# Three PSUM banks in turn, instead of two, behind the transposes, query projections and dense products of a grouped attention

### What does this kernel compute?

```
q  = (x @ w_q)  .reshape(b, sq, 4 groups, 4 heads each, 128)
k, v = split(x @ w_kv)                     # 4 groups of 128
scores = einsum('bqgpd,bkgd->bgqpk', q, k) * 128**-0.5      # causal
probs  = softmax(scores)
ctx    = einsum('bgqpk,bkgd->bqgpd', probs, v).reshape(b, sq, 16*128)
out    = einsum('bse,eh->bsh', ctx, w_dense)
```

### What does the change do?

The shared uses go through banks 4, 5 and 3 in turn, and TensorE waits for the use three places before instead of two. Every reader and writer takes its bank from the new helper.

```diff
+        def rt_bank(use):
+            return bank[(4, 5, 3)[at_rt[use] % 3]]
+
         def wait_rt_bank(eng, use):
-            i = at_rt[use] - 2
+            i = at_rt[use] - 3
             if i >= 0:
                 eng.wait_ge(s[{"t": "tp_lo", "q": "qp_lo", "d": "dn_acc"}[RT[i][0]]], count_rt(RT[i]))
...
             def make_q(h, c):
                 use = ("q", h, c)
                 wait_rt_bank(pe, use)
-                products(bank[4 + at_rt[use] % 2], lambda p, k: WQ1[:, p, k, DH * h:DH * (h + 1)],
+                products(rt_bank(use), lambda p, k: WQ1[:, p, k, DH * h:DH * (h + 1)],
...
-                                ins = pe.transpose(bank[4 + at_rt[use] % 2][:, P * b:P * (b + 1)], P1[:, m % 3, HALF * c + P * b:HALF * c + P * (b + 1)], ident)
+                                ins = pe.transpose(rt_bank(use)[:, P * b:P * (b + 1)], P1[:, m % 3, HALF * c + P * b:HALF * c + P * (b + 1)], ident)
```

More of the change, by code:

```diff
@@ L952, in queries_high @@
                 act.wait_ge(s["qp"], 2 * h + c + 1)
-                copy(QH1[:, h % 2, 0, HALF * c:HALF * (c + 1)], bank[4 + at_rt[("q", h, c)] % 2]).then_inc(s["qp_hi"], 1)
+                copy(QH1[:, h % 2, 0, HALF * c:HALF * (c + 1)], rt_bank(("q", h, c))).then_inc(s["qp_hi"], 1)
             def grouped():
@@ L992, in grouped @@
                             nb = min(4, block_of(m) + 1 - 4 * c)
-                            copy(PT1[:, m % 3, 0, HALF * c:HALF * c + P * nb], bank[4 + at_rt[use] % 2][:, 0:P * nb]).then_inc(s["tp_hi"], 1)
+                            copy(PT1[:, m % 3, 0, HALF * c:HALF * c + P * nb], rt_bank(use)[:, 0:P * nb]).then_inc(s["tp_hi"], 1)
                     if 0 <= n < STEPS:
@@ L1376, in dense @@
                     wait_rt_bank(pe, use)
-                    products(bank[4 + at_rt[use] % 2], lambda p, k: WO1[:, p, 2 * b + k, P * (c % 2):P * (c % 2 + 1)],
+                    products(rt_bank(use), lambda p, k: WO1[:, p, 2 * b + k, P * (c % 2):P * (c % 2 + 1)],
                              lambda p, k: CT1[k][:, p, HALF * (c // 2):HALF * (c // 2 + 1)], PASSES3).then_inc(s["dn"], 1)
@@ L1716, in queries_low @@
                 cols = slice(HALF * c, HALF * (c + 1))
-                dve.tensor_tensor(QH1[:, h % 2, 1, cols], bank[4 + at_rt[("q", h, c)] % 2], QH1[:, h % 2, 0, cols], ALU.subtract).then_inc(s["qp_lo"], 1)
+                dve.tensor_tensor(QH1[:, h % 2, 1, cols], rt_bank(("q", h, c)), QH1[:, h % 2, 0, cols], ALU.subtract).then_inc(s["qp_lo"], 1)
             def grouped():
@@ L1750, in accumulate @@
                     acc = ACC1[:, c % 2, HALF * (c // 2):HALF * (c // 2 + 1)]
-                    src = bank[4 + at_rt[use] % 2]
+                    src = rt_bank(use)
                     if b == 0:
@@ L1773, in grouped @@
                             cols = slice(HALF * c, HALF * c + P * nb)
-                            dve.tensor_tensor(PT1[:, m % 3, 1, cols], bank[4 + at_rt[use] % 2][:, 0:P * nb], PT1[:, m % 3, 0, cols], ALU.subtract).then_inc(s["tp_lo"], 1)
+                            dve.tensor_tensor(PT1[:, m % 3, 1, cols], rt_bank(use)[:, 0:P * nb], PT1[:, m % 3, 0, cols], ALU.subtract).then_inc(s["tp_lo"], 1)
                     if n >= 0:
```

### Where does the old version spend its time?

How to read it: one execution, slowest core, us unless ns; L and a number is a source line. 1 busy time by engine, 2 the same in 40 slices (tenths; PEclk the granted TensorE clock), 3 DMA queues, 4 the chain that set the end, 5 groups by cost and what they waited for, 6 DMA issues and landing times.

```text
span 1162.9 us, 20943 instructions
## 1 busy us (share of the span) xinstructions
PE 993.2 (85%) x7768; PEld 663.2 (57%) x7768; DVE 777.1 (67%) x1923; ACT 584.7 (50%) x1172; POOL 401.2 (35%) x261
## 2 busy tenths in 40 slices
PE   1799769888888888889989978889898989888697
PEld 1477612333333333478867746666666667666586
DVE  6846887787888785154587656666766666666654
ACT  1634224656665666643365445454545555455264
POOL 4010140224413440000035045454545455455344
PEclk8799857999999999989989999999999999999999
DMA  7010345315532411022000000000000000000001
GB/s 172 1 73 3 112 116 88 61 48 84 92 61 57 79 30 65 2 73 73 1 37 0 1 1 1 1 2 1 2 1 1 1 1 1 1 2 1 1 1 36
DMA packets 25685, 40.25 MB, mean 35 GB/s; under 512 B 3104, under 2 KB 21152, under 8 KB 23808
## 3 DMA queue, kind: packets, MB, share of 16 engines
q1 hardware_dynamic: 25584, 38.93, 14.3%
HBM read 32.88 MB, written 5.84 MB: 33 GB/s over the span
## 4 chain that ended last, share of the span: by engine, by line
PE 33%; DVE 10%; issue 4%; ACT 3%; POOL 0%; DVEq 0%; POOLq 0%; ACTq 0%
PE bank L1032 12%; PE pair L1367 7%; PE bank L1408 6%; DVE mx L1741 4%; PE bank L1396 4%; PE bank L1124 2%; DVE PT L1774 2%; ACT QH L792 1%; DVE xn L1756 1%; DVE xn L1506 1%; PE bank L1060 1%; ACT PT L792 1%; DVE stats L1496 0%; DVE rec L1766 0%; PE pair L1369 0%
## 5 line engine op out<-in xcount | busy, mean ns | idle before, releaser
L784 POOL TENSOR_SCALAR P<-P,rec 128x1024 f32<-128x1024 f32 (+7 forms) x128 | 220.5, 1724 | 213.4 <-DVE rec L1766 213.3
L908 ACT ACTIVATE PT<-bank 128x512 f32<-128x512 f32 (+2 forms) x320 | 159.6, 554 | 95.5 <-PE bank L1211 67.8
L1637 DVE CUSTOM_DVE_ANT_0 bank<-bank,stripS 128x512 f32<-128x512 f32 (+3 forms) x256 | 147.9, 606 | 31.9 <-PE bank L1184 30.4
L1184 PE MATMUL bank<-KT,QT 96*128 96x512 bf16 (+3 forms) x384 | 124.6, 362 | 32.9 <-DVE MX L1637 21.0
L1396 PE MATMUL bank<-ident,P 128*128 128x128 f32 x576 | 99.1, 281 | 45.9 <-DVE PT L1774 33.7
L1367 PE MATMUL pair<-KH,QH 128*128 128x512 f16 (+3 forms) x576 | 115.4, 328 | 5.6 <-ACT P L974 4.2
L974 ACT ACTIVATE P<-pair,nm 128x1024 f32<-128x1024 f32 (+7 forms) x128 | 95.5, 746 | 43.8 <-DVE nm L1745 43.8
L1408 PE MATMUL bank<-PT,VH 128*128 128x128 f16 x1728 | 117.3, 219 | 0.1
L1195 PE MATMUL bank<-QT,KT 128*128 128x512 bf16 (+3 forms) x384 | 103.0, 333 | 11.1 <-ACT PT L908 8.9
L1408 PEld LDWEIGHTS bank<-PT,VH 128*128 128x128 f16 x1728 | 107.0, 98 | 2.8 <-DVE PT L1774 0.2
L792 ACT ACTIVATE PT<-bank 128x384 f16<-128x384 f32 (+1 forms) x192 | 88.1, 489 | 39.9 <-PE bank L1396 39.1
(11 more groups left out here) (178 smaller groups left out, 1956.5 us busy)
## 6 DMA issues: line engine op xcount, KB each, us to landing
stripS<-band_rows SPq DMA_DIRECT2D x32, 128.0 KB, 2.2
KT<-qk_dram SPq DMA_DIRECT2D x21, 192.0 KB
qk_dram<-parts SPq DMA_DIRECT2D x12, 256.0 KB, 2.2
cprow<-cp SPq DMA_DIRECT2D x9, 256.0 KB, 11.1
stripT<-seq_dram SPq DMA_DIRECT2D x24, 88.0 KB, 9.2
q_raw<-w_gu SPq DMA_DIRECT2D x4, 512.0 KB, 10.7
w_raw<-w_dense SPq DMA_DIRECT2D x2, 1024.0 KB, 6.7
w_raw<-w_q SPq DMA_DIRECT2D x2, 1024.0 KB, 4.9
```

The lines of the kernel that those rows point to most:

```text
L784: pool.tensor_scalar(rows, rows, rec1[:, m % 4:m % 4 + 1], None, ALU.mult).then_inc(s["pn"], 1)
L908: act.activation(PT[:, jb % 2, h0 + hs[0]:h0 + hs[-1] + 1, o:o + ni], src, ACT.Exp).then_inc(s["s2_exp"], 1)
L1184: pe.matmul(ring_bank(use)[:, 0:nj], queries(g)[0:ROWS, h, P * ib:P * (ib + 1)], KT3[0:ROWS, g % 3, h, j0:j0 + nj], start=True, stop=True) ...
L1637: dve.tensor_tensor_reduce(out, out, stripS[:, h, HALF - nj:HALF], 1.0, LOWEST, ALU.add, ALU.max, mx).then_inc(s["s1_max"], 1)
```

### What were the times without the change?

| what | value |
|---|---|
| median time | 1169.88 us (fastest 1167.11) |
| profiled execution: its time, its span | 1164.86 us, 1162.9 us |
| TensorE busy | 993.2 us (85%) |
| VectorE busy | 777.1 us (67%) |
| ScalarE busy | 584.7 us (50%) |
| GpSimd busy | 401.2 us (35%) |
| granted TensorE clock, mean of the span | 0.956 of full speed |
| grouped attention, by its score products (L1367) | 669.6 to about 1088 us |
| chain that ended last: TensorE, VectorE, ScalarE | 33%, 10%, 3% |

### What did the forecast say?

The prediction took TensorE to bound the grouped attention. About 80% of 39.3 us of waits, 32 us, would go from about 1168 us, with nothing given back later: 1136 us, range 1125 to 1153.

### Faster or slower?

The edit saved 3.3% of the run time.

| | before | after |
|---|---|---|
| median time | 1170.9 us (1167.11 to 1171.92, and one execution of 1632.95) | 1131.18 us (1127.7 to 1132.28) |
| ratio after to before, 95% interval | | 0.9666 (0.963 to 0.9702) |
| profiled execution: its time, its span | 1164.86 us, 1162.9 us | 1127.7 us, 1124.9 us |
| first to last transpose of the stage | 678.6 to 1085.6 us: 407.0 us | 678.2 to 1045.9 us: 367.7 us |

The execution of 1632.95 us was a slow one and is left out of the ratio; without it the median before is 1169.88 us. The kernel is 39.7 us faster by the medians, 38.7 us without that execution. Of the 38.0 us between the two profiled spans the stage gives 39.3 us; up to its first transpose 0.4 us go, and 1.7 us come back after its last one (77.3 us to the end before, 79.0 us after).

The account below looks back on a forecast made before the run.

Parts of the forecast that it names:

- TensorE is the limit of the grouped attention, and its idle time stands before the transposes, for banks that VectorE has not emptied: Grouped attention, 128 steps: TensorE busy 62.50 of 70 us, some 45 us idle over the stage, nearly all before transposes.
- Mostly the waits for transposed tiles, less those for projections and dense products: Waits before the transposes: 30.8 us for the probabilities' low parts, 4.5 us for dense sums, 4.0 us for query low parts.
- 39.3 us of idle time can go: TensorE's waits before the transposes for VectorE to empty the two banks, 39.3 us together; about 80%, 32 us, expected to go.
- Some waits come back at the exponential that frees a pair of score banks and at the rows that GpSimd normalises, about a fifth: After a projection, some waits come back at these next limits, so about 80% of the 39.3 us goes.
- A tile is late because VectorE, held behind the projection, takes the maximum first: Around a query projection: VectorE sits 3.43 us, makes the low part, takes the maximum (1.08 us), then empties; TensorE stands 0.54 us.
- Nothing is given back later: After the grouped attention: nothing of the 32 us is given back, because the next layer starts when this stage ends.
- The rival that a denser stage would be granted a lower clock: Grouped attention: clock 0.85 instead of 1.00 makes 375 us of TensorE work 441 us, kernel near 1191 us; slower 0.03.
- The rival that half of the idle time comes back at the pairs of score banks: Grouped attention: the waits merely move to the score pairs and half comes back, kernel near 1150 us; no separate chance given.

### Why was the prediction right, and which term was mis-sized?

The main cause: TensorE no longer waits for the bank that was used two uses before. With three banks kept but that old wait put back, the kernel took 1168.46 us, where the kernel before took 1170.34 us beside it (ratio 1.0001, 0.9977 to 1.0025); without the wait 1131.18 us, 0.9666 times the time before.

- *TensorE is the limit of the grouped attention, and its idle time stands before the transposes, for banks that VectorE has not emptied*: right. That idle time fell from 45.9 to 5.6 us on the profile's rows of matmuls, TensorE's busy time in a middle stretch of 70 us rose from 62.50 to 67.03 us, and the stage, from its first transpose to its last, became 39.3 us shorter.
- *Mostly the waits for transposed tiles, less those for projections and dense products*: right. With the old wait kept behind tiles alone the kernel took 1163.12 us, with it kept behind projections and dense products alone 1144.36 us: 31.9 and 13.2 us over the kernel after.
- *39.3 us of idle time can go*: this is the mis-sized term. It was read from the matmul rows. TensorE's weight loads have rows of their own, and on these the idle time before the transposes was 77.6 us and fell to 17.4 us, so that 60.2 us went. One wait shows the difference: 0.54 us on the matmul row, 0.78 us on the weight-load row, and 0.77 us less from the first transpose to the next product once it was gone.
- *Some waits come back at the exponential that frees a pair of score banks and at the rows that GpSimd normalises, about a fifth*: the right places, too small a share. On the weight-load rows the idle time before the scores grew by 20.0 us, a third of the 60.2 us; waits for the exponential went from 4.6 to 24.4 us there, those for GpSimd's rows from 0.4 to 8.4 us (these are inside the 17.4 us). 60.2 - 20.0 = 40.2 us net against the predicted 32 (80% of 39.3): the two errors pulled against each other, which was luck, and the range held the time. That the stage became shorter by just 39.3 us, the idle time read from the matmul rows, is chance too, since the idle time of those rows fell by only 29.5 us net. The sum also set out from 1168 us, 1.9 us under the median before of 1169.88 us.
- *A tile is late because VectorE, held behind the projection, takes the maximum first*: the timelines show that order both before and after. It was tried by emptying the tiles before the maximum, with two banks. The waits for tiles went from 33.7 to 1.4 us, but the kernel took 1232.08 us, since the later maximum cost TensorE 41.6 us at the exponential and 35.0 us at GpSimd. So that order is no way to the gain. The trace before bears the step out for most of the waits: in 37 of 48, 24.6 of 33.7 us, the tile had been copied for 0.37 to 1.60 us when VectorE took it, coming from a low part or a sum and then the maximum. In the other 11, 9.1 us, VectorE took it 0.03 us after ScalarE's copy, which the prediction did not have. No run isolates the two.
- *Nothing is given back later*: nearly. From the last transpose to the end 77.3 us became 79.0 us; in the last 75 us the granted clock was 0.90 instead of 0.93.
- The rival that a denser stage would be granted a lower clock fell: the granted clock stayed at 1.00 in every full 70 us stretch of the stage but the first, which had 0.98 before and after. The rival that half of the idle time comes back at the pairs of score banks fell: a third did.

The Trainium skill, Perfetto Trace Analysis, section Matmuls, has it that independent matmul groups should rotate through different PSUM banks, so that the emptying of one overlaps the matmuls of the next. This case agrees, and shows that the distance of the wait is what counts: three banks under the two-bank wait gained nothing (ratio 1.0001).

### What carries over to other kernels?

Where one in-order engine empties the banks of several kinds of work, a bank more with the wait moved one use back lets TensorE pass a late one; in this kernel that gave about 39 us of 1170 for no added work, as one bank of a score pair was never used by the steps on that pair. Look at the idle time of the weight loads too, and not of the matmuls alone: here it followed the time of the stage more closely in most kernels. Look ahead to who waits next: here a third of the freed time came back at the exponential. Do not buy it with the order of an engine that feeds the next step: putting the emptying before the maximum cost 61.7 us (1232.08 against 1170.34).

### What did the runs show that was not expected?

A gap before TensorE's matmuls can be longer than their rows show. The 576 transposes had 99.1 us of busy time before and 85.7 us after, at the same work and the same clock, and the matmul rows' net idle time fell by 29.5 us while the stage became 39.3 us shorter. The weight loads' idle time before transposes and scores fell by 40.2 us net, and over six kernels its differences followed those of the stage within 2 us for the four whose stage lay up to 39.4 us over the kernel after, and within 10 us for the one that lay 102.8 us over it. The matmul rows missed by 0.5 to 9.9 us for the four and by 27.7 us for the one. The Trainium skill, Perfetto Trace Analysis, section Identifying the Most-Contended Engine, calls the busy share of the matmuls a poor measure of how near a kernel is to the roofline, because they are pipelined, and names the share of peak arithmetic and the busy share of the weight loads instead. The trace agrees as to busy time: for the same transposes it shows 62.9 and 64.6 us of weight loads before and after, against 99.1 and 85.7 us of matmuls. That the idle time of the weight loads prices a wait is what these six kernels show, and not what that section states.
